# Attention logits in one sum of seventeen numbers, their extremes kept on the way, and the sums' buffer cleared by GpSimd

## The chip, the cores and the metric

One core of a Trainium2 chip. The metric is the device time of one execution in microseconds (us); lower is better. The engines are called PE (TensorE), DVE (VectorE), ACT (ScalarE), POOL (GpSimd) and SP (SyncE, which here only issues DMAs).

## What is computed

One graph attention layer: 6,250 nodes, 100,000 edges, width 128, 8 heads of 16.

```
h = relu(layernorm(x))
hidden = h[src] @ ni_w.T + ni_b + h[dst] @ nj_w.T + nj_b + edge @ e_w.T + e_b
hidden = where(hidden >= 0, hidden, 0.2 * hidden).reshape(E, 8, 16)
logit = einsum("ehd,hd->eh", hidden, attn_proj)
ex = exp(logit - segment_max(logit, src)[src]);  score = ex / segment_sum(ex, src)[src]
message = (concat(h[dst], edge) @ msg_w.T + msg_b).reshape(E, 8, 16) * score
out = x + segment_sum(message, src) @ out_w.T + out_b
```

## The kernel before

The kernel runs seven functions one after the other; between two of them all engines meet (lines 88 and 89: semaphores cleared, a barrier). `tables` makes the node tables, `edges` multiplies the edge features and scatters rows, sorted by the source node's bucket of 128 nodes, to DRAM. A row has 128 numbers of hidden features already scaled by the attention weights, 8 numbers that are the plain sums of each head's 16 (the linear part, at `pl.LIN`), a node id, and the message.

**`logits`** (line 1099 on) reads the rows back in 224 groups of 512 edges (J = 4 tiles of 128), W = 8 groups to a turn of the loop, 28 turns. Each engine runs its own stream; `staggered` gives each step a lag in groups, and every buffer has a semaphore. For a group u:
- SP (L1094) issues two DMAs of 140 KB into `half[u]`, once the group eight earlier has been added (`summed` or `half_added`) and its linear part has been read (`line_kept`). It reads its row numbers from SBUF once for two groups (L1083).
- POOL subtracts the bucket's first node (L1197, L1200) and copies the linear part, 32 numbers, into the logits (`keep_line`, L1205).
- PE spreads the node numbers (L1148), ACT turns them into a one-hot matrix in two passes (L1180, L1186, into `one_t[u]`, eight buffers), PE picks the nodes' part with 12 matmuls (L1166) and, for even groups, adds `half` by 4 more (L1169).
- DVE adds `half` for odd groups (`add_half`, L1221, lag 4), takes the bent part max(x, 0) * bend (`bend`, L1228, lag 5), reduces 16 numbers a head (`head_bends`, L1236, lag 6) and adds the result to the linear part in the logits (`add_line`, L1243, lag 7).

**`spread_of_logits`** (L1249 on) finds the largest and the smallest logit: DVE reduces the whole of `t.logits`, 7168 numbers a partition, twice (L1284, L1285), PE turns the two columns, and a chain of small DVE steps (L1286 to L1300) sets `less_top`, which the exponentials subtract, and `wide`, a flag. `maxima` does its work only where the flag is set; it is not set here.

**`sums`** (L1450 on) loads the messages of the same 224 groups (SP and ACT issue one DMA each a group, L1094), ACT takes the exponentials (L1517), POOL multiplies the messages by them (L1539), DVE makes one-hot matrices (L1572), PE sums by node (L1554), and DVE adds the sums to `nodes_flat` (L1584, twice a group). Its DVE stream begins with two clears: the tail of `xs` (L1566) and the whole of `nodes_flat`, 6800 numbers a partition (L1568). The second clear raises the semaphore `added` by 6, and all later waits on `added`, on DVE and PE, count from there. SP's first load waits for the first clear. `output` divides, projects and stores.

Of the kernel before, what the change touches and what calls it, by code (L numbers as in the profile page):

```python
# [23 lines left out]
BF16 = mybir.dt.bfloat16  # L24
# [6 lines left out]
J = 4  # L31
# [73 lines left out]
def gnn_kernel(nc, x, src, dst, edge_attr, w_node, w_edge, w_out, ni_b, nj_b, e_b, msg_b, out_b,  # L105
# [5 lines left out]
    with ExitStack() as whole:  # L111
# [24 lines left out]
        t.tile_max = t.shared[:, pl.ST * H:2 * pl.ST * H].rearrange("p (h t) -> p h t", h=H)  # L136
        t.node_max = t.shared[:, 2 * pl.ST * H:3 * pl.ST * H].rearrange("p (h t) -> p h t", h=H)
# [961 lines left out]
def logits(nc, pl, t):  # L1099
# [3 lines left out]
    with ExitStack() as ctx:  # L1103
# [3 lines left out]
        def sems(name):  # L1107
# [10 lines left out]
        summed, half_added, bent_ready, bends_ready, line_kept, logit_ready = map(  # L1118
            sems, ("hidden_summed", "half_added", "bent_ready", "bends_ready", "line_kept",
                   "logit_ready"))  # L1120
# [8 lines left out]
        with nc.Block() as block:  # L1129
# [13 lines left out]
            def _(pe):  # L1143
# [11 lines left out]
                def hidden(i, u):  # L1155
# [4 lines left out]
                    for j in range(J):  # L1160
# [4 lines left out]
                        for k, part in enumerate(parts):  # L1165
                            last = nc.tensor.matmul(to, one_t[:, u, j * P:(j + 1) * P], part,  # L1166
                                                    start=k == 0, stop=k == 2 and not on_tensor(u))
# [8 lines left out]
            def _(act):  # L1176
# [6 lines left out]
                def one_hot(i, u):  # L1183
                    act.wait_ge(away_ready[u], i + 1)
                    wait_used(act, summed[u], i)
                    nc.scalar.activation(one_t[:, u, :], away[:, u % 2, :], ACT.Relu,  # L1186
# [5 lines left out]
            def _(pool):  # L1192
# [11 lines left out]
                def keep_line(i, u):  # L1204
                    nc.gpsimd.tensor_copy(  # L1205
                        t.logits[:, ds((i * W + u) * J * H, J * H)].rearrange("p (j h) -> p j h", j=J),
                        half[:, u, :].rearrange("p (j f) -> p j f", f=H2)[:, :, pl.LIN:pl.LIN + H]
                        ).then_inc(line_kept[u], 1)

                staggered(pool, N_IT, [(0, node_in_bucket), (0, keep_line)], W)  # L1210

            @block.vector
            def _(dve):
# [19 lines left out]
                def head_bends(i, u):  # L1233
# [499 lines left out]
```

## Time and profile before

| | us |
|---|---|
| median of 3 runs | 1994.35 |
| lowest and highest of them | 1992.94, 1997.64 |
| the profiled execution's own time | 1999.63 |
| its span, first to last instruction | 1997.3 |
| logits, about | 1204 to 1632 |
| spread_of_logits and maxima, about | 1633 to 1654 |
| sums, about | 1654 to 1965 |

The table's stages are read from the timeline. Busy time is what an engine spends in instructions with data; register work, semaphore waits and the issuing of DMAs are not in it, so a queue that only issues DMAs looks idle in a busy table. A start-to-start distance on DVE is somewhat less than the duration written beside an instruction, because the next one starts before the last has ended.

### The profile page before, as it was taken

Reading aid. Unit: us, or ns where it says so; the run is one execution under the profiler, and the core shown is the slowest. Engines: PE = TensorE matmul, PEld = TensorE weight load, DVE = VectorE, ACT = ScalarE, POOL = GpSimd, SP = SyncE. Lnnn points to the kernel's source line nnn. Section 1 sums busy time; section 2 is a strip of 40 time slices with the busy share of each in tenths; the row PEclk is TensorE's granted clock in tenths of the full one; section 3 lists DMA queues with packets and bytes.
Section 4 is the critical chain, followed back from the end, with each engine's and each line's share of the span. In section 5 each row is a group of like instructions: output and inputs, shape, how many; then the busy total and the mean of one; then the engine's idle time right before and its main releaser. Section 6 shows DMA issues by size and latency. Waiting matters only on the chain. (4 is left out here: it accounts for less than half of the span.)

```text
span 1997.3 us, 53387 instructions
## 1 busy us (share of the span) xinstructions
PE 1656.3 (83%) x13461; PEld 1338.0 (67%) x13462; DVE 1475.0 (74%) x3879; ACT 816.8 (41%) x1429; POOL 1159.2 (58%) x1711
## 2 busy tenths in 40 slices
PE   0869998898898888888888757888888856888886
PEld 0527776676676666666776646777777745777776
DVE  4547877777677677777676545888888897888886
ACT  0144444343344343334344325667666632222222
POOL 0006777777777777777777762222222216777775
PEclk9999999999999999999999878999999988999998
DMA  3035665555555555555555645666666627888783
GB/s 102 32 109 178 193 187 181 181 186 188 179 186 181 186 189 186 181 184 189 182 181 187 143 134 143 155 154 152 155 153 152 155 69 187 205 206 210 203 206 90
DMA packets 363287, 330.66 MB, mean 166 GB/s; under 512 B 36442, under 2 KB 311196, under 8 KB 363250
## 3 DMA queue, kind: packets, MB, share of 16 engines
q1 hardware_dynamic: 262290, 186.00, 36.3%
q0 software_dynamic: 37632, 112.05, 15.3%
q10 hardware_dynamic: 63328, 32.19, 6.3%
q8 instruction: 14, 0.23, 0.0%
q14 instruction: 23, 0.19, 0.0%
HBM read 208.06 MB, written 122.44 MB: 165 GB/s over the span
## 5 line engine op out<-in xcount | busy, mean ns | idle before, releaser
L819 POOL DMA_INDIRECT sorted_rows<-rows,place x784 | 790.7, 1009 | 255.7 <-issue 198.1
L931 PE MATMUL psum<-w_edge,feat_t 128*128 128x256 f32 x1568 | 494.3, 398 | 0.0
L872 ACT COPY rows<-psum 128x1024 f32<-128x1024 f32 x196 | 198.5, 1013 | 551.1 <-PE psum L937 343.0
L937 PE MATMUL psum<-windows,dst_hot_t 128*128 128x256 bf16 x2352 | 406.1, 281 | 0.0
L937 PEld LDWEIGHTS psum<-windows,dst_hot_t 128*128 128x128 bf16 x2352 | 232.6, 99 | 137.7 <-issue 10.8
L1554 PE MATMUL psum<-wm,one_s 128*128 128x136 f32 x1792 | 267.1, 292 | 45.9 <-DVE one_s L1572 39.7
L1539 POOL TENSOR_TENSOR wm<-msg,wm 128x512 f32<-128x512 f32 x224 | 235.8, 1059 | 102.5 <-ACT wm L1517 95.9
L1554 PEld LDWEIGHTS psum<-wm,one_s 128*128 128x128 f32 x1792 | 223.7, 191 | 89.2 <-issue 74.0
L931 PEld LDWEIGHTS psum<-w_edge,feat_t 128*128 128x128 f32 x1568 | 246.3, 196 | 12.3
L1197 POOL TENSOR_TENSOR rel_bf<-half,tile_base 128x4 bf16<-128x4 f32 x224 | 45.2, 202 | 316.2 <-DMA half<-sorted_rows 316.2
L1166 PE MATMUL psum<-nodes,one_t 128*128 x1792 | 221.7, 220 | 0.0
L1180 ACT ACTIVATE away<-psum,less_p 128x512 bf16<-128x512 f32 x224 | 153.9, 687 | 151.2 <-PE psum L1148 141.8
L1166 PE MATMUL psum<-node_a,one_t 128*128 x896 | 184.4, 222 | 37.7 <-issue 37.6
L1169 PE MATMUL psum<-half,ident 128*128 128x128 f32 x896 | 196.8, 302 | 0.0
L1040 DVE TENSOR_REDUCE rows<-rows 128x32 f32<-128x512 f32 x196 | 133.6, 682 | 59.1 <-ACT rows L872 56.2
L992 DVE TENSOR_TENSOR place<-place_f,pad_off 128x4 int32<-128x4 f32 x196 | 32.2, 164 | 195.8 <-DMA sorted_rows<-rows,place 180.9
L897 PE MATMUL psum<-ident_bf,dst_hot 128*128 128x128 bf16 x784 | 78.8, 224 | 113.4 <-DVE dst_hot L956 113.1
L1517 ACT ACTIVATE wm<-shared,less_top 128x32 f32 (+1 forms) x224 | 71.9, 321 | 226.9 <-PE psum L1554 225.9
L1584 DVE TENSOR_TENSOR nodes<-nodes,psum 128x136 f32 x448 | 131.6, 294 | 39.9 <-PE psum L1554 1.7
L1186 ACT ACTIVATE one_t<-away,ones 128x512 bf16<-128x512 bf16 x224 | 159.2, 711 | 0.0
L1572 DVE TENSOR_TENSOR one_s<-rel,psum 128x512 f32<-128x512 f32 x224 | 152.1, 680 | 4.8 <-issue 4.8
L1228 DVE SCALAR_TENSOR_TENSOR bent<-psum,attn 128x512 f32<-128x512 f32 x224 | 152.3, 680 | 0.0
(177 smaller groups left out, 2799.2 us busy)
## 6 DMA issues: line engine op xcount, KB each, us to landing
half<-sorted_rows SPq DMA_DIRECT2D x448, 140.0 KB, 2.7
feat<-in_edge_attr SPq DMA_DIRECT2D x195, 256.0 KB, 3.0
msg<-sorted_rows ACTq DMA_DIRECT2D x224, 128.0 KB, 3.2
msg<-sorted_rows SPq DMA_DIRECT2D x224, 128.0 KB, 3.2
windows<-dst_table SPq DMA_DIRECT2D x196, 128.0 KB, 2.1
sorted_rows<-rows,place POOLq DMA_INDIRECT x784
dst_table<-bm_out SPq DMA_DIRECT2D x50, 128.0 KB, 1.7
node_a<-in_x SPq DMA_DIRECT2D x24, 128.0 KB
```

Of the source, the lines that this page charges most:

```text
L819: nc.gpsimd.indirect_dma_start(out=t.rows[:, :], out_offset=bass.IndirectOffsetOnAxis(ap=place[:, u, j:j + 1], axis=0), in_=rows[:, u, j * ...
L872: nc.scalar.copy(rows_view(u), prod_view(u)).then_inc(rows_ready[u], 1)
L931: last = nc.tensor.matmul(to, feat_t[:, u % 2, j * P:(j + 1) * P], t.w_edge[:, :], start=True, stop=not near)
L937: last = nc.tensor.matmul(to, dst_hot_t[:, u % 2, j * P:(j + 1) * P], part, start=False, stop=k == 2)
L1166: last = nc.tensor.matmul(to, one_t[:, u, j * P:(j + 1) * P], part, start=k == 0, stop=k == 2 and not on_tensor(u))
L1169: last = nc.tensor.matmul(to, t.ident[:, :], half[:, u, j * H2:j * H2 + D], start=False, stop=True)
L1180: nc.scalar.activation(away[:, u % 2, :], rel_ps[u], ACT.Abs, bias=t.less_p[:, :]).then_inc(away_ready[u], 1)
L1186: nc.scalar.activation(one_t[:, u, :], away[:, u % 2, :], ACT.Relu, bias=t.ones[:, 0:1], scale=-1.0).then_inc(one_t_ready[u], 1)
L1228: v.scalar_tensor_tensor(bent[:, u, :].rearrange("p (j d) -> p j d", d=D), hid_ps[u].rearrange("p (j d) -> p j d", d=D), 0.0, under(t.bend ...
L1539: nc.gpsimd.tensor_tensor(tiles[:, :, 0:D].rearrange("p j (h d) -> p j h d", d=HD), msg[:, u, :].rearrange("p (j h d) -> p j h d", j=J, d=HD),
L1554: last = nc.tensor.matmul(sum_ps[u][:, (j // K) * WM:(j // K + 1) * WM], one[:, u, j * P:(j + 1) * P], wm[:, u % 4, j * WM:(j + 1) * WM], ...
L1572: v.tensor_tensor(one[:, u, :].rearrange("p (j n) -> p j n", j=J), over(t.rel[:, ds((i * W + u) * J, J)], P), under(lane_ps, J), ALU.is_eq ...
```

## The change

Logits: `bent` is now laid out as 17 numbers a head. `bend` writes the first 16 of each; POOL writes the seventeenth, the linear part, with a tensor_tensor (times one) at lag 2 in place of the copy into the logits; DVE's reduction runs over 17 and writes the logits itself; `add_line` and the buffer `bends` go. `one_t` has four buffers in place of eight. A new DVE step `extremes`, once a turn, reduces the turn's 256 logits to a maximum and a minimum, behind eight waits. spread_of_logits: the two large reductions run over the 28 kept maxima and minima; POOL clears `nodes_flat` and the tail of `node_a` (which is `xs`) there. sums: the two DVE clears, SP's wait and the head start of 6 in `added` go.

```
@@ logits
-        one_t = sb("one_t", [P, W, J * P], BF16)
-        bent = sb("bent", [P, W, J * D])
-        bends = sb("bends", [P, 4, J * H])
+        one_t = sb("one_t", [P, W // 2, J * P], BF16)
+        bent = sb("bent", [P, W, J * H * (HD + 1)])
+        bent_heads = [bent[:, u, :].rearrange("p (k d) -> p k d", d=HD + 1) for u in range(W)]
...
                 def one_hot(i, u):
                     act.wait_ge(away_ready[u], i + 1)
-                    wait_used(act, summed[u], i)
+                    wait_back(act, summed, i, u, W // 2)
...
                 def keep_line(i, u):
-                    nc.gpsimd.tensor_copy(
-                        t.logits[:, ds((i * W + u) * J * H, J * H)].rearrange("p (j h) -> p j h", j=J),
-                        half[:, u, :].rearrange("p (j f) -> p j f", f=H2)[:, :, pl.LIN:pl.LIN + H]
-                        ).then_inc(line_kept[u], 1)
-
-                staggered(pool, N_IT, [(0, node_in_bucket), (0, keep_line)], W)
+                    pool.wait_ge(loaded[u], i * (16 * Q) + 16 * Q)
+                    wait_used(pool, logit_ready[u], i)
+                    nc.gpsimd.tensor_tensor(
+                        bent_heads[u][:, :, HD:HD + 1].rearrange("p (j h) d -> p j (h d)", j=J),
+                        half[:, u, :].rearrange("p (j f) -> p j f", f=H2)[:, :, pl.LIN:pl.LIN + H],
+                        t.ones[:, 0:J * H].rearrange("p (j h) -> p j h", j=J), ALU.mult).then_inc(line_kept[u], 1)
+
+                staggered(pool, N_IT, [(0, node_in_bucket), (2, keep_line)], W)
...
-                    wait_used(dve, bends_ready[u], i)
-                    v.scalar_tensor_tensor(bent[:, u, :].rearrange("p (j d) -> p j d", d=D),
-                                           hid_ps[u].rearrange("p (j d) -> p j d", d=D),
-                                           0.0, under(t.bend[:, :], J), ALU.max,
-                                           ALU.mult).then_inc(bent_ready[u], 1)
+                    wait_used(dve, logit_ready[u], i)
+                    v.scalar_tensor_tensor(
+                        bent_heads[u][:, :, 0:HD].rearrange("p (j h) d -> p j h d", j=J),
+                        hid_ps[u].rearrange("p (j h d) -> p j h d", j=J, d=HD),
+                        0.0, under(t.bend[:, :], J).rearrange("p j (h d) -> p j h d", d=HD),
+                        ALU.max, ALU.mult).then_inc(bent_ready[u], 1)
+
+                def head_sums(i, u):
                     dve.wait_ge(bent_ready[u], i + 1)
                     dve.wait_ge(line_kept[u], i + 1)
+                    v.tensor_reduce(t.logits[:, ds((i * W + u) * J * H, J * H)], bent_heads[u],
+                                    AX.X, ALU.add).then_inc(logit_ready[u], 1)
+
+                def extremes(i, u):
+                    if u < W - 1:
+                        return
+                    for k in range(W):
+                        dve.wait_ge(logit_ready[k], i + 1)
+                    now = t.logits[:, ds(i * (W * J * H), W * J * H)]
+                    v.tensor_reduce(t.highest[:, ds(i, 1)], now, AX.X, ALU.max)
+                    v.tensor_reduce(t.lowest[:, ds(i, 1)], now, AX.X, ALU.min)
+
+                staggered(dve, N_IT, [(4, add_half), (5, bend), (6, head_sums), (7, extremes)], W)
@@ spread_of_logits
+            @block.gpsimd
+            def _(pool):
+                nc.gpsimd.memset(t.nodes_flat[:, :], 0.0).then_inc(nodes_cleared, 1)
+                nc.gpsimd.memset(t.node_a[:, pl.WHOLE_N * pl.D:pl.NT * pl.D], 0.0).then_inc(nodes_cleared, 1)
+                pool.wait_ge(nodes_cleared, 2)
...
-                v.tensor_reduce(ends[:, 0:1], t.logits, AX.X, ALU.max)
-                chain.then(v.tensor_reduce(ends[:, 1:2], t.logits, AX.X, ALU.min))
+                v.tensor_reduce(ends[:, 0:1], t.highest, AX.X, ALU.max)
+                chain.then(v.tensor_reduce(ends[:, 1:2], t.lowest, AX.X, ALU.min))
@@ sums
-                sp.wait_ge(x_cleared, 1)
...
-                    wait_used(pe, added, (i * W + u) * Q)
+                    if isinstance(i, int) and i * W + u < BANKS:
+                        pass
+                    else:
+                        pe.wait_ge(added, (i * W + u) * Q - Q * (BANKS - 1))
...
-                v.memset(t.xs[:, pl.WHOLE_N * D:pl.NT * D], 0.0).then_inc(x_cleared, 1)
                 dve.wait_ge(lane_ready, 1)
-                v.memset(t.nodes_flat[:, :], 0.0).then_inc(added, Q * (BANKS - 1))
...
-                        dve.wait_ge(added, unit + Q * (BANKS - 1))
+                        wait_used(dve, added, unit)
```

## Rows read from the trace of the kernel before

**Rows 1.** Busy time (instructions) of PE, PEld, DVE, ACT, POOL: logits, then sums.
```profile
1204.00:1632.00 428.00, 372.19 (x4480) 333.20 (x4480) 366.53 (x784) 290.54 (x448) 112.15 (x672) 0.99 0.61 150
...
1662.40:1966.00 303.60, 267.10 (x1792) 223.73 (x1792) 257.84 (x672) 70.73 (x220) 233.72 (x223) 0.99 0.78 199
```

**Rows 2.** Who waited for whom, 1230 to 1600 us (total, times, longest).
```profile
POOL rel_bf L1197 <- DMA half<-sorted_rows: 270.3, 197, 4.1
...
DVE psum L1221 <- PE psum L1166: 46.1, 90, 2.6
```

**Rows 3.** Queues' own work (ns min/median/max), then first issues of two turns on SP.
```profile
L1083 SPq TENSOR_LOAD <-unit_row x224: 294/298/521, 1200.3 to 1947.4; - x112
...
L1083 DVEq FUSED_REGOPS  x104: 57/57/111, 1682.2 to 1959.8; - x104
...
L1094 SPq DMA_DIRECT2D half<-sorted_rows x448: 542/543/1382, 1200.9 to 1617.8; - x150
...
1395.29 0.55 SPq L1094 DMA_DIRECT2D half<-sorted_rows  x1
...
1410.23 0.54 SPq L1094 DMA_DIRECT2D half<-sorted_rows  x1
```

**Rows 4.** DVE's timeline in a steady turn of logits.
```profile
1402.40 0.18 DVE L1243 TENSOR_TENSOR shared<-shared,bends 128x32 f32 x1
1402.50 0.68 DVE L1228 SCALAR_TENSOR_TENSOR bent<-psum,attn 128x512 f32<-128x512 f32 x1
```

**Rows 5.** DVE instructions by line: two reductions, a packed and a strided write.
```profile
L1236 DVE TENSOR_REDUCE bends<-bent 128x32 f32<-128x512 f32 x224 | 151.0, 674 | 0.0
...
L968 DVE TENSOR_TENSOR windows<-windows 128x256 bf16<-128x256 f32 x196 | 88.0, 449 | 6.7
...
L963 DVE TENSOR_TENSOR windows<-windows 128x256 f32<-128x256 f32 x196 | 82.8, 423 | 2.4 <-DMA windows<-dst_table 2.3
...
L615 DVE TENSOR_REDUCE most<-group_row 1x1 f32<-1x196 f32 x1 | 0.3, 336 | 0.0
```

**Rows 6.** DVE's timeline, end of logits to the first work of sums.
```profile
1627.81 0.69 DVE L1221 TENSOR_TENSOR psum<-psum,half 128x512 f32<-128x512 f32 x1
...
1631.58 0.31 DVE L1243 TENSOR_TENSOR shared<-shared,bends 128x32 f32<-128x32 f32 x2
1633.20 7.62 DVE L1284 TENSOR_REDUCE extremes<-shared 128x1 f32<-128x7168 f32 x1 [1.32 <-PEq L89]
...
1648.39 0.15 DVE L1286 TENSOR_SCALAR extremes<-extremes 128x1 f32<-128x1 f32 x1
...
1651.17 0.14 DVE L1300 CAST wide<-narrow 1x1 int32<-1x1 f32 x1
...
1656.13 5.72 DVE L1568 MEMSET nodes<- 128x6800 f32 x1 [1.44 <-issue]
1661.77 1.81 DVE L1572 TENSOR_TENSOR one_s<-rel,psum 128x512 f32<-128x512 f32 x3
```

**Rows 7.** POOL instructions by line: two clears and the weighing of messages.
```profile
L1539 POOL TENSOR_TENSOR wm<-msg,wm 128x512 f32<-128x512 f32 x224 | 235.8, 1059 | 102.5 <-ACT wm L1517 95.9
...
L379 POOL MEMSET meta_i<- 98x1024 int32 x1 | 1.0, 952 | 0.3 <-POOLq L1726 0.3
...
L381 POOL MEMSET nodes<- 128x256 f32 x1 | 0.3, 313 | 0.0
```

**Rows 8.** The first work of sums on PE and on POOL, from their timelines.
```profile
1662.45 2.86 PE L1554 MATMUL psum<-wm,one_s 128*128 128x136 f32 x11 [12.28 <-DVE one_s L1572]
...
1660.03 2.07 POOL L1539 TENSOR_TENSOR wm<-msg,wm 128x512 f32<-128x512 f32 x2 [38.78 <-ACT wm L1517]
```

**Rows 9.** Who waited for whom, 1700 to 1950 us (sums).
```profile
PE psum L1554 <- DVE one_s L1572: 24.4, 106, 0.3
DVE one_s L1572 <- issue: 4.4, 23, 0.2
```

**Rows 10.** A four-element DVE copy that runs beside POOL's DMA issues in `edges`.
```profile
L994 DVE COPY rows<-id x196: 158/173/462, 154.0 to 1180.2; 128x4 f32 x188, 128x4 f32<-128x4 f32 x8
```

More of the change, by code:

```diff
@@ L136, in gnn_kernel @@
         t.tile_max = t.shared[:, pl.ST * H:2 * pl.ST * H].rearrange("p (h t) -> p h t", h=H)
+        t.highest, t.lowest = (t.shared[:, pl.ST * H + k * (pl.SG // W):pl.ST * H + (k + 1) * (pl.SG // W)]
+                               for k in range(2))
         t.node_max = t.shared[:, 2 * pl.ST * H:3 * pl.ST * H].rearrange("p (h t) -> p h t", h=H)
@@ L1112, in logits @@
         away = sb("away", [P, 2, J * P], BF16)
-        one_t = sb("one_t", [P, W, J * P], BF16)
-        bent = sb("bent", [P, W, J * D])
-        bends = sb("bends", [P, 4, J * H])
+        one_t = sb("one_t", [P, W // 2, J * P], BF16)
+        bent = sb("bent", [P, W, J * H * (HD + 1)])
+        bent_heads = [bent[:, u, :].rearrange("p (k d) -> p k d", d=HD + 1) for u in range(W)]
         loaded, rel_ready, rel_spread, away_ready, one_t_ready = map(
             sems, ("half_loaded", "rel_ready", "rel_spread", "away_ready", "one_t_ready"))
-        summed, half_added, bent_ready, bends_ready, line_kept, logit_ready = map(
-            sems, ("hidden_summed", "half_added", "bent_ready", "bends_ready", "line_kept",
-                   "logit_ready"))
+        summed, half_added, bent_ready, line_kept, logit_ready = map(
+            sems, ("hidden_summed", "half_added", "bent_ready", "line_kept", "logit_ready"))
         rel_ps = [t.psum[:, u % 4, :] for u in range(W)]
@@ L1165, in hidden @@
                         for k, part in enumerate(parts):
-                            last = nc.tensor.matmul(to, one_t[:, u, j * P:(j + 1) * P], part,
+                            last = nc.tensor.matmul(to, one_t[:, u % (W // 2), j * P:(j + 1) * P], part,
                                                     start=k == 0, stop=k == 2 and not on_tensor(u))
@@ L1184, in one_hot @@
                     act.wait_ge(away_ready[u], i + 1)
-                    wait_used(act, summed[u], i)
-                    nc.scalar.activation(one_t[:, u, :], away[:, u % 2, :], ACT.Relu,
+                    wait_back(act, summed, i, u, W // 2)
+                    nc.scalar.activation(one_t[:, u % (W // 2), :], away[:, u % 2, :], ACT.Relu,
                                          bias=t.ones[:, 0:1], scale=-1.0).then_inc(one_t_ready[u], 1)
@@ L1226, in bend @@
                     dve.wait_ge(summed[u] if on_tensor(u) else half_added[u], i + 1)
-                    wait_used(dve, bends_ready[u], i)
-                    v.scalar_tensor_tensor(bent[:, u, :].rearrange("p (j d) -> p j d", d=D),
-                                           hid_ps[u].rearrange("p (j d) -> p j d", d=D),
-                                           0.0, under(t.bend[:, :], J), ALU.max,
-                                           ALU.mult).then_inc(bent_ready[u], 1)
-                def head_bends(i, u):
-                    dve.wait_ge(bent_ready[u], i + 1)
-                    wait_back(dve, logit_ready, i, u, 4)
-                    v.tensor_reduce(bends[:, u % 4, :], bent[:, u, :].rearrange("p (k d) -> p k d", d=HD),
-                                    AX.X, ALU.add).then_inc(bends_ready[u], 1)
@@ L1239, in add_line @@
-                def add_line(i, u):
-                    dve.wait_ge(bends_ready[u], i + 1)
-                    dve.wait_ge(line_kept[u], i + 1)
-                    at = ds((i * W + u) * J * H, J * H)
-                    v.tensor_tensor(t.logits[:, at], t.logits[:, at], bends[:, u % 4, :],
-                                    ALU.add).then_inc(logit_ready[u], 1)
-                staggered(dve, N_IT, [(4, add_half), (5, bend), (6, head_bends), (7, add_line)], W)
+                    wait_used(dve, logit_ready[u], i)
@@ L1265, in spread_of_logits @@
         order = sem("spread_order")
+        nodes_cleared = sem("nodes_cleared")
         ends_ready, ends_turned, diag_ready, top_ready = map(
@@ L1474, in sums @@
         assert XN * XT == pl.WHOLE_N and X0 + XN < N_IT
-        x_cleared = sem("x_cleared")
         BANKS = 4
```

## The prediction

> **What bounds the kernel now.** I first read the busy time by stretch [rows 1], because the change touches stages with different limits. In logits PE is busy 372 us of 428 and DVE 367, so neither fills it. In sums DVE is busy 258 of 304 us.
>
> Next I read who waits in logits. DVE's only wait there is for PE, 46.1 us in 370, and POOL waits 270 us for loads to land [rows 2]. So everything comes just in time behind the loads, and the question is what paces them. The same view asked for SP's own queue lists no wait at all from 1230 to 1600. SP spends 0.543 us on each issue, 16 issues a turn, and 0.298 us on each of 4 register loads a turn, 9.9 us together; the rest is its register work. The first issues of two neighbouring turns lie 1410.23 - 1395.29 = 14.94 us apart [rows 3]. Twenty-eight turns of that are 418 us, which is the stage. **Logits is paced by SP's stream of instructions**, which the change leaves as it is.
>
> DVE is the second fullest: 366.5 / 28 = 13.1 us of each 14.94 [rows 1], so some 1.85 us a turn are free.
>
> In the stretch from 1633.20 to 1651.31 DVE runs one chain that every engine waits for. The two large reductions take 1648.39 - 1633.20 = 15.19 us of it, the small steps behind them 1651.31 - 1648.39 = 2.92 us [rows 6].
>
> In sums DVE hardly ever waits (4.4 us in 250) while PE waits for DVE's one-hot matrices [rows 9]. The stage follows DVE's stream from its start to its end, and DVE starts late: the clear from 1656.13 holds the first one-hot until 1661.77 [rows 6]. PE's first matmul, at 1662.45, waited for it, while POOL had the first weighed messages at 1660.03 + 1.06 = 1661.09 [rows 7, 8].
>
> **The change, part by part.**
>
> *The sum of seventeen and the adds that go.* Each of the 8 adds of a turn occupies DVE for 1402.50 - 1402.40 = 0.10 us before the next starts [rows 4], 0.8 us a turn. Each reduction gets 32 elements more, at 7.62 us / 7168 = 1.06 ns an element [rows 6], 0.034 us, 0.27 us a turn. The bending step writes runs of 16 numbers with a gap of one. I take it at its present 0.68 us [rows 4]. The nearest row of a strided DVE write is 0.026 us dearer over 256 elements than its packed neighbour [rows 5], which gives 0.05 us for 512 as the upper end, 0.4 us a turn; the lower end is zero. All of this lies in DVE's free 1.85 us. If that cover were gone, each 0.1 us a turn would cost 2.8 us.
>
> *The extremes.* Two reductions of 256 elements a turn. From 0.336 us for 196 elements [rows 5] and 1.06 ns for each further one, 0.40 us each; the second starts early, so 0.7 us for both. The eight waits are satisfied by then, but DVE's queue has to pass them. They cost between nothing and 1.44 us, the idle time that this queue once spends before an instruction without waiting for anything [rows 6]; I take 0.3 us, near the lower end, because the reduction in front of them hides some 0.6 us of the queue's work. Net on DVE: 0.27 + 0.7 + 0.3 - 0.8 = +0.5 us a turn, which leaves 1.35 us free. It comes as one lump of 1.0 us. Behind it in DVE's queue stand the next odd group's adding and the bends that PE and SP wait for, but their buffers are four (PE) and eight (SP) groups deep, and a group takes 14.94 / 8 = 1.87 us. **Cost in the loop: zero.**
>
> *POOL's step and four buffers of one_t.* POOL's tensor_tensor of 32 elements costs its fixed part and at most 32 x 2.07 ns = 0.07 us (1.059 us / 512 = 2.07 ns an element [rows 7]) in place of a copy of the same 32, on an engine busy 112 of 428 us [rows 1]. Behind its new waits are the next group's node numbers, for which PE waits; `logit_ready` asks for a reduction eight groups back, passed long before. SP's wait on `line_kept` moves from the landing of a group to two groups later, 3.7 us, against eight groups of depth. ACT's wait asks for a matmul four groups back; PE runs the group after that before it spreads the numbers that ACT needs anyway. All zero.
>
> *The tail of logits.* Behind the last adding, at 1627.81, DVE works without a gap until 1631.89 [rows 6]. Five adds leave this tail and five reductions grow (-0.5 + 0.2 us), and the last extremes come on its end (+0.7 us). **+0.4 us** on the path; ends 0 and 1.0.
>
> *The spread stage.* The two reductions over 28 numbers cost about 0.2 us each, so DVE's chain would end near 1633.2 + 0.4 + 2.9 = 1636.5. POOL's clear, which starts with the stage, is longer. From 0.313 us for 256 elements and 0.952 us for 1024 [rows 7] a further element costs 0.83 ns, so 6800 elements cost 0.95 + 5776 x 0.00083 = 5.76 us and the small clear behind it 0.25 us: it ends at 1639.2. The stage's last work then ends at 1639.2 and not at 1651.31: **-12.1 us**. DVE's chain is hidden under the clear, by 2.7 us. Lower end of the time: the clear costs nothing beyond DVE's chain, -14.8 us. Upper end: each element costs POOL as much as in its two-input row, 2.07 ns [rows 7]: 14.1 us and the small clear, so that the stage ends at 1647.5 and saves 3.8 us. I take the clears' own rows, since they are the same operation.
>
> *The start of sums.* Without the clears DVE's first one-hot is ready within a microsecond of the stage's start. What is late next is POOL's first weighed group at 1661.09, held by ACT's register loads, DMA issues and table load. PE starts near 1661.15 and not at 1662.45, and all that follows DVE comes earlier by the same: **-1.3 us** (ends 0 and -1.3). SP loses its wait for a clear and issues its first load a little earlier; nothing waits for that load here. The waits on `added` compare with other constants. A register instruction more or less a turn on DVE, 0.057 us as a rule [rows 3], would be 28 x 0.057 = 1.6 us either way; I take zero, as the number of waits is the same.
>
> *Sum:* -12.1 - 1.3 + 0.4 = **-13.0 us**. Against the profiled execution that is 1999.63 - 13.0 = 1986.6. That execution is 5.3 us above the median of the runs; the terms are differences within one stage each, so I take them off the median: 1994.35 - 13.0 = **1981.4 us**, 0.65% less. The three runs before spread over 4.7 us, so about 0.2%, or 4 us, is what a measurement here can tell from no change.
>
> **A rule against the change.** A DVE copy of 4 elements, 0.173 us as a rule, took up to 0.462 us in `edges` while POOL issued indirect DMAs [rows 10]. So a small DVE step can be held by POOL.
> The Trainium skill, in "SBUF — State Buffer", section "Who interferes with whom", says that a DVE copy or tensor_scalar between SBUF operands that runs in a two-port mode and a GpSimd instruction exclude each other for the whole instruction, whoever starts first. By that rule one such step of DVE's chain would wait for the whole clear, and the gain would be that of the rival below; no row here shows a clear and a DVE step together.
>
> **The rivals.**
> *DVE's chain waits for the clear (0.15).* If the step at L1286 stands until the clear's end at 1639.2, the chain's 2.9 us come on top: the stage ends at 1642.1, saves 9.2 us, and the time is 1994.35 - 9.2 - 1.3 + 0.4 = 1984.3. For it speaks the stretched copy [rows 10]; against it that the steps have one element a partition, so that a second port has nothing to fetch, and that most rows of that copy are not stretched.
> *POOL's long clear is slow (0.05).* At the upper end above: 1994.35 - 3.8 - 0.9 = 1989.7. Against it stand two clears whose cost grows evenly [rows 7].
> *DVE becomes the bound of logits (0.05): slower.* The place is the loop, the mechanism a dearer bend, with its gaps in the output, or a lump that PE and SP do feel. DVE has 1.35 us a turn to give. Beyond that each microsecond a turn costs 28 us, and the gain of 13.0 is gone at 0.46 us more, so at 1.35 + 0.46 = 1.81 us a turn, or bends of 0.68 + 0.23 = 0.91 us. At half as long again, 1.02 us, the turn grows by 8 x 0.34 - 1.35 = 1.4 us, and the time is 1994.35 - 13.0 + 38 = 2019. Against it: the strided row costs 0.1 ns an element more, not 0.6 [rows 5].
> *Sums changes its pace by one register instruction (0.05):* 1979.8 or 1983.0.
> *The clear is not felt at all (0.04):* DVE's chain ends the stage, 1978.7.
> The forecast itself has 0.66.
>
> **How the numbers follow.** The forecast, the register case, the unfelt clear and the waiting chain lie between 1978.7 and 1984.3; with two microseconds for the scatter of a median, 1977 to 1987 holds them and half of the way to the slow clear. Outside lie the slower rival and the far half of the slow clear. The rivals that are faster hold 0.95 in all; I leave 0.05 for a clear or a loop that costs enough to come out within 0.2%, or for something unseen there. So faster 0.91, same 0.04, slower 0.05.
>
> **What would show it.** Right: SP's turn in logits stays at 14.94 us and its queue shows no wait; DVE's idle time there shrinks by under a microsecond a turn; bends at 0.68, reductions at 0.71, extremes near 0.40 us. In the spread stage a POOL clear near 5.8 us outlasts DVE's chain. PE's first matmul of sums comes right behind POOL's first weighing. Wrong: a longer turn; a DVE step that starts with the end of the clear; a clear far from 5.8 us; a turn of sums that changes.

## The result, and the profile after

The kernel after takes 1989.13 us in the median (6 runs, 1985.32 to 1992.16), beside 1995.15 us for the kernel before on the same chip (6 runs). The ratio is 0.9967, with a 95% interval of 0.9952 to 0.9983: **6.0 us faster, where 13.0 were forecast and 1987 was the upper end of the range**. A repeat gave 1991.12 against 1999.2 us, 0.9961 [0.9948, 0.9974].

The profiled execution took 1989.35 us. For each kernel I took the barriers between the functions from the timeline of DVE's queue; the stretches between them are, in us:

| stage | before | after | difference | forecast |
|---|---|---|---|---|
| tables | 145.52 | 145.45 | -0.07 | 0 |
| edges | 1054.69 | 1059.97 | **+5.28** | 0 |
| logits | 432.89 | 432.72 | -0.17 | +0.4 |
| spread_of_logits | 19.05 | 8.47 | -10.58 | -12.1 |
| maxima | 2.07 | 2.07 | 0 | 0 |
| sums | 311.38 | 308.04 | -3.34 | -1.3 |
| output | 31.67 | 30.21 | -1.46 | 0 |

The stages that the change touches gave more than the forecast. A third of it went back in a stage that it does not touch.

**Logits** is as it was. By stretch (start and end, us, then busy us and instructions of PE, PEld, DVE, ACT, POOL, the granted clock, the DMA share, GB/s), logits and sums, to lay beside [rows 1]:

```profile
1209.00:1637.00 428.00, 372.35 (x4480) 332.82 (x4480) 367.17 (x616) 290.32 (x448) 123.87 (x672) 0.99 0.61 150
1655.70:1956.70 301.00, 267.13 (x1792) 223.87 (x1792) 255.56 (x669) 71.03 (x221) 234.38 (x223) 0.99 0.78 202
```

DVE has 168 instructions fewer in logits and the same busy time. Its timeline in one turn shows the reduction over 544 numbers and the two extremes, which start 0.32 us apart; the next adding starts 0.33 us behind the second. The group costs 1401.73 - 1401.08 = 0.65 us:

```profile
1400.45 0.71 DVE L1240 TENSOR_REDUCE shared<-bent 128x544 f32 x1
1401.08 0.41 DVE L1249 TENSOR_REDUCE shared<-shared  x1
1401.40 0.41 DVE L1250 TENSOR_REDUCE shared<-shared  x1
1401.73 0.69 DVE L1224 TENSOR_TENSOR psum<-psum,half 128x512 f32<-128x512 f32 x1
1402.33 0.68 DVE L1231 SCALAR_TENSOR_TENSOR bent<-psum,attn 128x512 f32<-128x512 f32 x1
```

SP's first issues of two neighbouring turns still lie 1410.92 - 1395.97 = 14.95 us apart, as in [rows 3]:

```profile
1395.97 0.54 SPq L1096 DMA_DIRECT2D half<-sorted_rows  x1
...
1410.92 0.54 SPq L1096 DMA_DIRECT2D half<-sorted_rows  x1
```

**The spread stage** has a step that the forecast did not have. DVE's timeline (start and duration in us), against [rows 6]:

```profile
1638.25 0.18 DVE L1297 TENSOR_REDUCE extremes<-shared 128x1 f32<-128x28 f32 x1 [1.24 <-PEq L89]
1638.35 0.17 DVE L1298 TENSOR_REDUCE extremes<-shared 128x1 f32<-128x28 f32 x1
1638.56 0.15 DVE L1299 TENSOR_SCALAR extremes<-extremes 128x1 f32<-128x1 f32 x1
1639.17 0.28 DVE L1302 TENSOR_REDUCE tops<-psum 2x1 f32<-2x128 f32 x1 [0.47 <-PE psum L1288]
1639.49 4.50 DVE L1303 TENSOR_SCALAR diag<-ident,tops 2x2 f32<-2x2 f32 x1
1644.67 0.16 DVE L1307 COPY extremes<-psum 128x2 f32<-128x2 f32 x1 [0.67 <-PE psum L1290]
...
1645.62 0.14 DVE L1313 CAST wide<-narrow 1x1 int32<-1x1 f32 x1
```

and POOL's, with its first weighing of messages in sums behind it:

```profile
1638.21 5.76 POOL L1281 MEMSET nodes<- 128x6800 f32 x1 [11.78 <-POOLq L89]
1643.92 0.33 POOL L1282 MEMSET node_a<- 128x256 f32 x1
1654.55 5.12 POOL L1550 TENSOR_TENSOR wm<-msg,wm 128x512 f32<-128x512 f32 x5 [10.30 <-ACT wm L1528]
```

The clear takes the 5.76 us that two rows of before had given. But a step on four numbers, issued at 1639.49 and ending at 1643.99, stands for as long as the clear lasts (1643.97). What is left of DVE's chain, 1645.77 - 1643.99 = 1.8 us, comes behind it.

**Sums** starts as forecast. PE's first matmul comes 7.1 us behind the stage's barrier in place of 8.2, and it is POOL's weighing that it waits for:

```profile
1655.76 6.45 PE L1568 MATMUL psum<-wm,one_s 128*128 128x136 f32 x38 [11.13 <-POOL wm L1550]
```

Its turn, which was to stay, went from 10.79 to 10.70 us (start to start at the loop's branch on DVE, a mean over the loop).

**Edges** ran before any changed instruction. POOL's scatters, by line (duration in ns, least, median and most, then first and last start in us), after and, as the second fence, in the repeat of the kernel before (*before again* in the table below):

```profile
L821 POOL DMA_INDIRECT sorted_rows<-rows,place x784: 977/979/1499, 159.3 to 1197.0; - x196
```
```profile
L819 POOL DMA_INDIRECT sorted_rows<-rows,place x784: 971/973/1489, 159.4 to 1187.6; - x196
```

POOL has little slack in edges. The costliest groups of the page after (busy time, mean ns, idle time ahead, and how much of it waited for nothing that the profile shows) have it so:

```profile
L821 POOL DMA_INDIRECT sorted_rows<-rows,place x784 | 798.2, 1018 | 253.6 <-issue 199.3
```

Of its 253.6 us without work, POOL spent 199.3 waiting for nobody, so longer scatters go almost straight into the stage. Against the repeat of before, each takes 6 ns more in the median, 784 x 0.006 = 4.7 us, and 95 in place of 73 are stretched over 1.1 us. Together POOL's busy time in them grows by 798.2 - 789.3 = 8.9 us, and the stage by 1059.97 - 1050.65 = 9.3.

### The profile page after: what moved, and what is told of

It is laid out like the page before. It is cut to its first block and busy times, and to the rows that moved or that the text cites. A ratio compares the mean times of both kernels' runs of the same rounds, so it can differ in the third digit from the quotient of the medians.

```text
span 1987.0 us, 53200 instructions
## 1 busy us (share of the span) xinstructions
PE 1653.3 (83%) x13461; PEld 1332.4 (67%) x13462; DVE 1456.0 (73%) x3709; ACT 816.5 (41%) x1429; POOL 1184.0 (60%) x1713
## 5 line engine op out<-in xcount | busy, mean ns | idle before, releaser
L821 POOL DMA_INDIRECT sorted_rows<-rows,place x784 | 798.2, 1018 | 253.6 <-issue 199.3
L1240 DVE TENSOR_REDUCE shared<-bent 128x544 f32 (+1 forms) x224 | 158.5, 708 | 0.0
```

The costliest lines, as they stand in the source:

```text
L821: nc.gpsimd.indirect_dma_start(out=t.rows[:, :], out_offset=bass.IndirectOffsetOnAxis(ap=place[:, u, j:j + 1], axis=0), in_=rows[:, u, j * ...
L1240: v.tensor_reduce(t.logits[:, ds((i * W + u) * J * H, J * H)], bent_heads[u], AX.X, ALU.add).then_inc(logit_ready[u], 1)
```

## The experiments

All timed results are medians against the kernel before on the same chip, with the 95% interval of the ratio. L821 is POOL's busy time in that line's scatters (L819 in kernels that keep the functions ahead of it as they were).

| kernel | this, us | before, us | ratio | edges | L821 busy, median ns | spread | sums |
|---|---|---|---|---|---|---|---|
| before again | 1999.52 | 1998.78 | 1.0002 [0.9992, 1.0011] | 1050.65 | 789.3, 973 | 19.06 | 311.97 |
| after again | 1991.12 | 1999.2 | 0.9961 [0.9948, 0.9974] | 1059.61 | 799.4, 979 | 8.48 | 308.14 |
| clears back on DVE | 1987.93 | 1999.2 | 0.9945 [0.993, 0.996] | 1057.99 | 798.3, 979 | 4.18 | 309.58 |
| diagonal by two inputs | 1989.05 | 1999.2 | 0.995 [0.9934, 0.9965] | 1057.04 | 797.8, 979 | 6.91 | 309.10 |
| head start back | 1995.17 | 1999.2 | 0.998 [0.9969, 0.999] | 1061.85 | 798.9, 981 | 8.48 | 311.41 |
| seventeen alone | 2003.87 | 1998.78 | 1.0021 [1.0012, 1.003] | 1059.05 | 799.5, 980 | 19.07 | 311.90 |
| extremes alone | 1991.43 | 1998.78 | 0.996 [0.9946, 0.9974] | 1053.81 | 791.1, 973 | 4.19 | 318.49 |
| clear on POOL alone | 1994.19 | 1998.78 | 0.9972 [0.9962, 0.9983] | 1050.84 | 788.8, 973 | 19.05 | 308.15 |
| extremes three times | 1993.37 | 1999.72 | 0.997 [0.9959, 0.9982] | 1057.46 | 797.3, 980 | 8.47 | 308.63 |
| extremes, split clear | 1988.02 | 1999.72 | 0.9941 [0.9928, 0.9954] | 1056.68 | 793.1, 976 | 4.12 | 313.64 |
| before, longer output | 1998.82 | 1999.72 | 0.9999 [0.999, 1.0007] | 1050.36 | 788.0, 973 | 19.05 | 311.90 |
| line by copy | 1983.5 | 1999.72 | 0.9923 [0.9908, 0.9938] | 1054.09 | 790.7, 976 | 8.47 | 309.07 |
| copy two units late | 1981.9 | 1994.93 | 0.9935 [0.9918, 0.9952] | 1050.63 | 788.8, 973 | 8.48 | 309.11 |
| product in the unit | 1989.86 | 1994.93 | 0.9975 [0.9966, 0.9985] | 1058.24 | 797.8, 979 | 8.48 | 308.08 |
| copy, two-input diagonal | 1979.91 | 1994.93 | 0.9922 [0.9901, 0.9944] | 1050.23 | 789.0, 973 | 6.91 | 308.32 |
| before, line by product | 2003.46 | 1994.93 | 1.0042 [1.0027, 1.0057] | 1061.18 | 799.0, 980 | 19.05 | 312.65 |
| one copy after logits | 1981.24 | 1995.69 | 0.9936 [0.9918, 0.9953] | 1049.51 | 789.4, 973 | 8.49 | 307.98 |
| one copy before edges | 1981.96 | 1995.69 | 0.9928 [0.9911, 0.9945] | 1050.27 | 789.8, 973 | 8.48 | 309.15 |

### After and before again

> The changed kernel once more, nothing edited. Its trace and that of before differ by 15.5 us in the stages that the change touches (logits 432.9 to 432.7, the spread stage 19.05 to 8.48, sums 311.4 to 308.1, output 31.7 to 30.2 us), while edges, whose code is the same, went from 1054.7 to 1060.0; and the medians differ by 6.0 us only. Theory: edges is longer in every execution of the changed program, by some 5 to 10 us, because each indirect DMA takes POOL a few ns more (median 979 ns against 974); then the profile here shows edges at 1057 or more and a median of 979 again. Rival: edges varies from execution to execution by chance; then it comes out anywhere from 1048 to 1062 and the medians of this job differ from before by more than 6 us.

> The kernel before, nothing edited. Five profiles of kernels with the changed program have edges at 1057.0 to 1061.9 us and a median indirect DMA of 979 to 981 ns; the one profile of before has 1054.7 us and 976 ns. Theory (edges is some 5 us longer with the changed program): edges at 1050 to 1056 us and a median of 974 to 977 ns here. Rival (chance of the execution): edges at 1057 or more, like the others.

Both came back. Between the two repeats edges differ by 9.0 us, more than the 5.3 of the first pair: the first profile of before had a median of 976 ns a scatter, its repeat 973. The two repeats ran on different chips; edges is long and short on one chip too, in the last kernels of the table. The longer edges are no accident of one execution.

### Who is held in the spread stage

*Clears back on DVE*, in sums as before, with a semaphore of their own; the waits on `added` stay as after:

```
-                nc.gpsimd.memset(t.nodes_flat[:, :], 0.0).then_inc(nodes_cleared, 1)
...
@@ sums, on DVE
...
+                v.memset(t.nodes_flat[:, :], 0.0).then_inc(nodes_cleared, 1)
```

> The changed kernel with both clears back on DVE at the start of sums, but the waits on the sums' semaphore still counted from zero. Theory (a small DVE step with two elements waits for POOL's clear, and the change of the constants alone shortens sums): the spread stage falls from 8.5 to about 4.3 us, since the diagonal step takes 0.22 us again; sums starts 1.2 us later relative to its stage, and its turn stays at 10.70 us. All in all 3 us faster than the changed kernel. Rival (the step waits for something else, such as PE's clock or a semaphore): the diagonal step stays near 4.5 us and the kernel is 1.2 us slower than the changed one. Edges: between 1048 and 1062; its median of an indirect DMA tells whether the 979 ns belong to the program's text.

Without a clear beside it the step takes 0.22 us, and the clear costs DVE 5.72 us in sums:

```profile
1638.07 0.22 DVE L1296 TENSOR_SCALAR diag<-ident,tops 2x2 f32<-2x2 f32 x1
...
1644.80 5.72 DVE L1578 MEMSET nodes<- 128x6800 f32 x1 [1.37 <-issue]
```

The stage shrinks to 4.18 us and sums grows by 1.5. So **this kernel is faster than the whole change**, by 8.47 - 4.18 - 1.54 = 2.8 us in these stages and by 3.2 us in the medians on one chip (1987.93 against 1991.12; the slowest run of the one lies 1.1 us above the fastest of the other). Once the extremes are kept, the stage is too short to hide POOL's 5.76 us, and on DVE the clear costs sums only 1.5 us.

*Diagonal by two inputs:*

```
-                v.tensor_scalar(diag[:, :], t.ident[0:2, 0:2], tops[:, 0:1], None,
+                v.tensor_tensor(diag[:, :], t.ident[0:2, 0:2], tops[:, 0:1].to_broadcast([2, 2]),
```

> The changed kernel with one DVE instruction exchanged: the diagonal of two numbers is made by a tensor_tensor of two SBUF inputs in place of a tensor_scalar. Theory (only the single-source form is held by POOL's clear): the step takes about 0.2 us while the clear runs, DVE's chain ends near 3.5 us after the stage's start, and POOL's two clears, 6.1 us, end the stage at about 6.6 us in place of 8.5: 1.9 us faster than the changed kernel. Rival (any DVE instruction with SBUF operands at that place is held until the clear ends): the step stays at 4.5 us and nothing is gained.

The same four products take 0.15 us beside the running clear, and the stage ends with the clear, as the forecast had it:

```profile
1636.60 0.15 DVE L1299 TENSOR_SCALAR extremes<-extremes 128x1 f32<-128x1 f32 x1
...
1637.53 0.15 DVE L1303 TENSOR_TENSOR diag<-ident,tops 2x2 f32<-2x2 f32 x1
```
```profile
1636.26 5.76 POOL L1281 MEMSET nodes<- 128x6800 f32 x1 [11.79 <-POOLq L89]
```

*The clear on POOL alone:* the kernel before with its clears moved to POOL.

> The kernel before with both clears moved to POOL in the spread stage and the semaphore counted from zero, and the two large reductions still over 7168 numbers. Theory: the clear of 5.8 us lies under reductions of 15.2 us, which it does not slow (they use no second port), and has ended before the diagonal step: the spread stage stays at 19.05 us; sums falls by 1.2 us for its start and by 2.5 us for its turn (10.79 to 10.70). Rival (the clear and the reductions hold each other): the spread stage grows by up to 5.8 us.

The large reductions run beside the clear at their old length (7.62 us, [rows 6]). The clear is over when the diagonal's turn comes, and the stage stays at 19.05. This part alone gives 3.8 us in sums.

```profile
1629.55 7.62 DVE L1291 TENSOR_REDUCE extremes<-shared 128x1 f32<-128x7168 f32 x1 [1.32 <-PEq L89]
```

So in these kernels GpSimd's memset stopped DVE's 2x2 tensor_scalar (4.50 us), but neither the tensor_tensor (0.15) nor a reduction (7.62) nor the tensor_scalar of one element a partition (0.15). The Trainium skill, "SBUF — State Buffer", section "Who interferes with whom", says that a tensor_scalar in a two-port mode and a GpSimd instruction shut each other out for a whole instruction, while a DVE instruction with two SBUF inputs collides only with a GpSimd one that reads. The traces agree with the first in the 4.50 us in place of 0.22, and with the second in the 0.15 us beside a memset, which reads nothing; that the held step ran in a two-port mode no run here shows, nor what a GpSimd instruction that reads would have done.

### The head start of `added`

The kernel after, with the constants of before in the waits on `added` (raised by 6 by a one-column clear):

```
-                    if isinstance(i, int) and i * W + u < BANKS:
-                        pass
-                    else:
-                        pe.wait_ge(added, (i * W + u) * Q - Q * (BANKS - 1))
+                    wait_used(pe, added, (i * W + u) * Q)
...
+                v.memset(head[:, :], 0.0).then_inc(added, Q * (BANKS - 1))
```

> The changed kernel with the head start of 6 in the sums' semaphore restored (given by a one-element DVE clear), so that the waits compare with the same values as before. Theory (the constants decide how many register instructions a turn has on DVE, which paces sums): the turn of sums goes from 10.70 back to 10.79 us, 2.5 us in all. Rival (the turn is shorter for another reason, such as the earlier start): it stays at 10.70.

The turn of sums goes from 10.70 back to 10.80 us, and the stage from 308.1 to 311.4: the constants give 28 x 0.10 = 2.8 of the 3.3 us (2.5 us by the pair of before and after, 28 x 0.09). All kernels with the new constants have 10.70, those with the clears on either engine too, but for one that also differs ahead of the loop (*split clear* below). DVE's 24 instructions with data and its queue's 52 a turn are the same in number and order. What differs is how long the queue's register operations take: 2283 ns a turn in place of 2380. Part of it stands right behind its loads of registers; with the head start back, and then after:

```profile
L1087 DVEq FUSED_REGOPS  x185: 66/77/81, 1700.5 to 1948.9; - x185
```
```profile
L1087 DVEq FUSED_REGOPS  x188: 47/56/92, 1700.5 to 1949.9; - x188
```

In all 20 profiles the sum is 2380 to 2386 ns with the old constants and 2282 to 2288 with the new ones. Why the constant makes an operation longer is not shown.

### The parts of logits

*Seventeen alone:* the change without extremes and without the moved clears.

> The kernel before with the sum of seventeen, POOL's line at lag 2 and four buffers of the one-hot matrix alone; the large reductions and both DVE clears stay where they were. Theory (logits is paced by SP's queue and DVE has room): the turn of logits stays at 14.95 us though DVE's work in a turn falls by about 0.5 us, logits within 0.7 us of 432.9, all other touched stages as before (19.05, 311.4). Rival (the eight adds were on the path): the turn falls by up to 0.8 us, 22 us in all. If edges comes out 3 us or more over that of before, its length follows the program and not the touched stages.

Logits takes 433.31 us, sums and spread are as before, and edges is 1059.05: **this part by itself makes the kernel 0.21% slower, and of the stages only edges grew by more than 1.1 us.** The two profiles differ by 8.4 us in edges; the medians differ by less, 2003.87 - 1999.52 = 4.4 us.

*Extremes alone:* `bends`, `add_line` and POOL's copy as before, with the step `extremes` and the short reductions.

> The kernel before with the extremes kept on the way and the spread stage reducing 28 numbers a side, nothing else: the adds, the copies and the clears stay. DVE gets 1.0 us more a turn, with the adds still there. Theory (DVE has 1.85 us free a turn): the turn of logits stays at 14.95 us, its tail grows by 0.5 to 1.0 us, the spread stage falls from 19.05 to 4.2 us: 14 us less in these stages. Rival (the lump of waits and reductions stalls PE or SP): the turn grows by 0.1 us or more, 3 us or more in all.

The spread stage is 4.19 us, and edges keeps 973 ns. The turn of sums, whose code is unchanged here, is 11.02 us in place of 10.79, which costs 6.5 us. DVE has the same instructions, and its register operations take as long (2386 ns a turn, 2380 before); its queue takes 0.10 us more behind the loop's branch and 0.11 more behind one load of a register, between instructions. It may be a matter of where the loop lies in DVE's program; that was not tried.

*Extremes three times:* four more reductions of 256 numbers a turn, into unused columns.

> The changed kernel with four more reductions of a turn's 256 logits (to places nobody reads), that is three times the extremes' work: about 4 x 0.33 = 1.3 us more on DVE in one lump a turn, 2.3 us in all. Theory (SP's queue paces logits and DVE has 1.35 us a turn left): the turn stays within 0.1 us of 14.96 us. Rival (there is no such room, or lumps are felt at once): the turn grows by 0.5 us or more, 14 us or more in all.

By stretch, DVE is 401.04 us busy in place of 367.17, and the turn of logits stays at 14.97 us:

```profile
1209.00:1637.00 428.00, 370.23 (x4476) 331.93 (x4476) 401.04 (x728) 289.93 (x448) 123.52 (x670) 0.99 0.62 149
```

33.9 / 28 = 1.2 us a turn more on DVE cost nothing in the loop, and the stage grew by 1.5 us, about the lump at its end. So DVE does not bound logits, while SP's queue, whose turn also stayed at 14.97 us, again lists no wait. It is SP that paces logits.

*Extremes, split clear:* extremes alone, with half of the clear on POOL, half on DVE in sums, the new constants, and the two-input diagonal.

> The kernel before with the parts that paid: extremes kept on the way (adds stay), POOL clears half of the buffer in the spread stage with the diagonal made by a two-input step, DVE clears the other half at the start of sums, and the semaphore counts from zero. From the parts: spread stage 4.2 us (the half clear of 2.9 us lies under it), sums 308.0, edges 1050 to 1054: 5 us faster than the changed kernel and 17 to 18 us faster than before. Rival: sums' turn is off as in the kernel with extremes alone (11.02 us), 6 us more, if the place of the loop in DVE's program decides it.

The stage is short (4.12 us), but the turn of sums is 10.91 us, again above 10.70 with the same instructions: 5.6 us more than expected in the stage. Edges, at 1056.68, is 2.7 us above what was expected, though its scatters have 976 ns.

### What makes edges longer

*Before, longer output:* 13 one-column clears on POOL at the end of the kernel before, so that its POOL program is as long as that of after.

> The kernel before with thirteen clears of one element added at the very end of POOL's stream, in output, where POOL has nothing to do: POOL's program is then as many instructions long as that of the changed kernel, and its work in edges and logits is untouched. Theory A1 (the length of POOL's program decides): edges at 1057 or more, 979 ns, the kernel 5 us slower than before. Theory A2 (the missing copy decides) or B: edges at 1050 to 1055 us, 973 to 976 ns, and no difference.

Nothing moved: a longer program by itself is not it.

*Line by copy:* after, with POOL's seventeenth number made by a copy in the group's own step; the wait on `logit_ready` stands one instruction earlier.

```
-                    nc.gpsimd.tensor_tensor(
+                    nc.gpsimd.tensor_copy(
...
-                staggered(pool, N_IT, [(0, node_in_bucket), (2, keep_line)], W)
+                staggered(pool, N_IT, [(0, node_in_bucket), (0, keep_line)], W)
```

> The changed kernel with POOL's tensor_tensor for the seventeenth number turned back into a copy at lag 0 (into the same place; its wait moves to the instruction ahead of it). All kernels with the sum of seventeen so far have edges at 1057.0 to 1061.9 us and a median indirect DMA of 979 to 981 ns; the four without it have 1050.7 to 1054.7 us and 973 to 976 ns, although edges runs before any of it. Theory A (POOL's program decides: its copy or its length): edges falls to 1050 to 1055 us and the median to about 973 ns, the kernel is 5 us faster than the changed one. Theory B (another engine's program or a buffer's address decides): edges stays at 1057 or more with 979 ns.

Edges was short again (976 ns) and the kernel faster than both. Kind and lateness of the step had changed together, so four kernels took them apart. *Copy two units late* is the copy at lag 2; *product in the unit* is the tensor_tensor at lag 0; both keep the earlier wait.

> The kernel in which GpSimd makes the seventeenth number by a copy, with that copy issued two units behind its unit instead of in it. If the lateness of the step, and so its place in GpSimd's program, is what makes the edges longer: edges 1057 to 1062 us, transfers of L821 979 to 981 ns in the median, and 1988 to 1990 us. If it is the kind of operation (a multiplication by ones with two inputs instead of a copy): edges 1050 to 1055 us, 973 to 976 ns, and 1983 to 1986 us.

> The same kernel with the copy replaced by the multiplication by ones, still in its own unit with the wait on the earlier instruction. If the kind of operation makes the edges longer: edges 1057 to 1062 us, 979 to 981 ns, about 1988 us. If the place does: edges 1050 to 1055 us, 973 to 976 ns, 1983 to 1986 us. Were both needed together, this one and the one with the late copy would both stay at 973 to 976 ns.

*Before, line by product:*

```
-                    nc.gpsimd.tensor_copy(
+                    nc.gpsimd.tensor_tensor(
...
+                        t.ones[:, 0:J * H].rearrange("p (j h) -> p j h", j=J), ALU.mult).then_inc(line_kept[u], 1)
```

> The kernel before with one edit: GpSimd's copy of the linear part is a multiplication by ones with two inputs, in the same place, in the same step. If the kind of operation alone makes the edges longer: edges 1057 us or more, 979 ns, and 0.2 to 0.4% slower than before. If the lateness or the new target buffer is needed for it: edges 1050 to 1055 us, 973 to 976 ns and within 0.1% of before.

*Copy, two-input diagonal:*

> The kernel with the copy in its own unit, and the 2x2 diagonal made by a two-input product, which was not held while GpSimd cleared. Spread stage 6.9 us in place of 8.5; the rest as with the copy alone, so 1.6 us less than its 1983.5 us: about 1982 us, ratio to before 0.9915. Were the edges of the copy kernel short by luck of its layout alone, they could be 1057 us here, and the time 1986 us or more.

The short edges outlasted a further edit, and the time is 2 us below what was expected. It is the kind of operation: 973 ns with a copy, late or not, 979 and 980 with a product, in the kernel of before as in that of after. In the kernel before that one edit costs 0.42%:

```profile
L819 POOL DMA_INDIRECT sorted_rows<-rows,place x784: 977/980/1498, 159.2 to 1199.1; - x196
```

The product itself is not slow (0.252 us against 0.212, on an engine with time to spare); the loss is in a stage that ended before it. Two last kernels left the change as it is and added one instruction. *One copy after logits*, behind POOL's clears:

```
+                nc.gpsimd.tensor_copy(spare_one[:, :], t.ones[:, 0:1])
```

> The changed kernel with one more instruction: GpSimd copies one column of ones into an unused one behind its two clears in the spread stage, once in the execution. If GpSimd keeps something from one execution to the next which any copy leaves as the edges want it: edges 1050 to 1055 us, 973 to 976 ns, and 1982 to 1985 us. If it takes the copy in every unit of the loop of logits, or a copy loop without products, one copy changes nothing: edges 1057 to 1062 us, 979 to 981 ns, about 1990 us.

*One copy before edges*, in the tables:

```
-                nc.gpsimd.memset(t.ones_bf[:, :], 1.0)
+                nc.gpsimd.tensor_copy(t.ones_bf[:, :], t.ones[:, :])
```

> The changed kernel with the 128x128 bfloat16 ones, in the first stage and so ahead of the edges, copied by GpSimd from the 32-bit ones in place of being filled. If a copy ahead of the edges in the same execution is what their transfers want: edges 1050 to 1055 us, 973 to 976 ns, and 1982 to 1985 us. If the copy must lie behind the edges (carried over to the next execution) or in the loop: edges 1057 to 1062 us, 979 to 981 ns, about 1990 us.

Both brought the short edges back, by a single instruction of 0.18 or 0.28 us. The added copy in POOL's timeline, and then, by line, the scatters of the first kernel:

```profile
1635.90 0.18 POOL L1285 COPY spare_one<-ones 128x1 f32<-128x1 f32 x1
```
```profile
L821 POOL DMA_INDIRECT sorted_rows<-rows,place x784: 972/973/1489, 160.7 to 1187.8; - x196
```

The same two by line in the second kernel:

```profile
L388 POOL CAST ones_bf<-ones x1: 281/281/281, 3.3 to 3.3; 128x128 bf16<-128x128 f32 x1
...
L821 POOL DMA_INDIRECT sorted_rows<-rows,place x784: 971/973/1492, 159.5 to 1187.3; - x196
```

**What is settled:** whether the scatters take 973 to 976 or 979 to 981 ns goes, in all 20 kernels and repeats profiled, with whether POOL's program holds at least one copy or cast, anywhere and however rarely, ahead of edges or behind them. **What is open:** by what means. Something would have to be set for the whole program, or be kept from one execution to the next; no run tells these apart. Nor is it known why some kernels with a copy have 976 and others 973. POOL's busy time in the scatters is 788.0 to 793.1 us with a copy and 797.3 to 799.5 without, and those over 1.1 us are 65 to 81 and 90 to 101. The stage as a whole follows less sharply: 1049.5 to 1056.7 us with a copy, 1057.0 to 1061.9 without, the longest of the former in the kernel with the split clear.

## Why the prediction was wrong, by its steps

**"POOL's step ... All zero."** This is the step that failed most. It priced the tensor_tensor against the copy on POOL in logits, and there it does cost nothing: SP's turn is the same. It left out that the kernel's last copy on POOL goes with it. That cost edges 5.3 us against the profile of before, and about 9 against its repeat. No row of before could have shown it, but the sum held a silent assumption, that a stage whose code is unchanged keeps its time, and the range had no room for that. With one copy added the kernel took 1981.24 us against 1995.69, 14.5 less. That this comes so near to the 13.0 of the forecast is in part luck: the held step gave 1.5 us less than its term, and sums and output gave more than theirs.

**The spread stage, -12.1.** It measured -10.6. The clear was forecast at 5.76 us and took 5.76. The assumption that "DVE's chain is hidden under the clear" failed: the mechanism was the rival given 0.15, *DVE's chain waits for the clear*, at a later step than the one it named (L1290 of before, not L1286). So less of the chain was left behind the clear, 1.8 us and not 2.9, and the price was 1.5 us where 2.9 were foreseen. With the diagonal made by two inputs the stage gave 19.05 - 6.91 = 12.1 us, the forecast's own figure. The rival's place, L1286, was one that the clear does not hold. The argument against it, that the steps have one element a partition, held for L1286 (0.15 us beside the clear) but not for the diagonal, which has two.

**The start of sums, -1.3.** It measured 7.07 - 8.23 = -1.16, with the waiting on POOL's weighing that the forecast named.

**"I take zero" for the register work in sums.** By the turn it measured 28 x 0.09 = -2.5, outside the 1.6 that one register instruction would have given; with the start that is 3.7 us, a little more than the stage's 3.34. That rival had 0.05 for both directions. The number of waits was indeed the same, and so was that of register instructions; with other constants the same ones took 97 ns less a turn.

**The loop of logits, zero, and its tail, +0.4.** The loop is right with its reason: SP's turn 14.95 us, reductions 0.71, bends 0.68, extremes 0.41 us. (Twenty-eight such turns are 418 us and not the whole stage, which takes 432.7 from barrier to barrier; its start and tail make the rest.) The eight waits, taken at 0.3 us a turn, cost nothing that the timeline shows. The tail is lost in a stage difference of -0.17. The slower rival, DVE as the bound of logits, had its test in the kernel with 1.2 us more a turn, which still cost nothing, below its break-even of 1.81.

**Not in the sum:** output, -1.5 us. The stage takes 30.1 to 31.9 us over the 20 profiles. Its granted clock is 0.84 after and 0.78 before, but *seventeen alone* takes 30.69 us at 0.79. No run tells why.

The sum that came out is -10.6 - 3.3 - 1.5 - 0.2 = -15.6 in the stages of the change and behind it, and +5.3 in edges: -10.3 in this pair of profiles, and -6.0 in the medians. The profile of before lay 4.5 us above its median; in its repeat edges was 4.0 us shorter.

## What to carry to other kernels

A change on one engine can alter what a stage pays that does not contain it, so compare every stage's length before looking for the reason in the stage that was edited. On this kernel it paid to keep one copy or cast in GpSimd's program, which scatters by indirect DMA; whether it pays elsewhere is not shown. When GpSimd is given a long instruction beside a chain of DVE, look at each tensor_scalar of the chain between SBUF tiles with more than one element a partition; a two-input form of the same step was not held by the memset here. And when a part has made a stage short, price the other parts again: the clear was worth moving alone (0.9972), but with the extremes kept it cost 2.8 us.

## What the runs showed of the hardware that was not expected

- GpSimd's indirect scatters took 979 to 981 ns in the median where its program held no copy or cast, 973 to 976 ns where it held even one. In the medians of the time, on one chip, that is 8.0 us of 2000 between the late copy and the product in the unit, and 8.5 in the kernel before; for the seventeen alone it was 4.4.
- A 2x2 tensor_scalar on DVE took 4.50 us beside a GpSimd memset that had begun 1.3 us earlier; as a tensor_tensor 0.15 us.
- Loops with the same instructions on DVE and its queue took 10.70, 10.79, 10.91 or 11.02 us a turn. The first two differ by constants in waits, with which the same register operations took 2283 or 2380 ns; the others differ in code ahead of the loop, and their cause stayed open.
- The fastest version run is the change with POOL's copy kept and the two-input diagonal: 1979.91 us against 1994.93, 0.9922 [0.9901, 0.9944]. With the clears back on DVE and a copy kept, a further 6.91 + 308.32 - 4.18 - 309.58 = 1.5 us less is my estimate from these stages; that was not run.
